# Where a router chain runs, and where row-maximum products stand: two moves at once in a two-layer graph and expert kernel

## The chip, the cores and the metric

One core of a Trainium2 chip runs the whole program. The metric is the device time of one execution in microseconds. TensorE, VectorE, ScalarE, GpSimd and SyncE each work through a queue of their own in program order, and wait for each other by semaphores. Where the text names PE, DVE, ACT, POOL and SP, as the profile does, these are the five in that order.

## The reference

Two layers act on x (2048 rows of 128) and a matrix adj (2048 x 2048). Each layer adds a graph part and an expert part to x:

```
x = x + L0_gnn(layernorm(x), adj)      # tanh-filtered adjacency times projected rows
x = x + L0_ffn(layernorm(x))           # 8 experts, two chosen per row
x = x + L1_gnn(layernorm(x), adj)      # normalised adjacency, elu
x = x + L1_ffn(layernorm(x))           # attention, then 8 experts, two chosen per row
```

The change lies in the last line. It is causal attention with 4 query heads of 32 and 2 key heads, with a residual sum. Then come an RMS norm, router logits for 8 experts, a softmax, the best two experts per row with their weights normalised, and a gated hidden layer of 341 per expert:

```
x = x + softmax(mask(q k^T / sqrt(32))) v wo^T
flat = rmsnorm(x);  probs = softmax(flat router_w^T);  best two, normalised
out += weight_e * ((silu(flat w1_e^T) * (flat w3_e^T)) w2_e^T)
```

## The kernel before, in words

Everything is tiled by 128 rows (16 tiles, TPC = 4 tiles make one of NC = 4 chunks of 512 rows). The graph parts and the first layer's experts end at about 290 us of the profile; they are not touched.

**Attention.** The list `steps` holds, for each chunk c of queries, its 4 diagonal key tiles and then the 4c tiles before them: 4, 8, 12 and 16 steps, numbered within a chunk by a turn, so that (2, 4) is the fifth step of chunk 2. In a step TensorE makes the scores of the next step for four heads (L1620), ScalarE takes exponentials in two pairs of heads (L1184), and TensorE multiplies by the values and, in the last chunk, by ones for the denominators (both L1628). In chunks 0 to 2 GpSimd adds up the exponentials (L911, two additions a step). The scores need the row maxima of the whole chunk first. So during the steps of chunk c TensorE also makes plain products for chunk c + 1 (units "max", L1528, 32, 48 and 64 for chunks 1 to 3), and VectorE reduces each from PSUM to its maximum (L2278). A unit "neg" transposes the finished maxima, VectorE negates them, and SyncE stacks them below the queries by DMA, before the next chunk's first scores can run. Units rotate over three PSUM banks, so TensorE runs at most three units ahead of VectorE.

**Order within a step.** TensorE's loop deals the units of a step among named places. Before: half of them behind the four scores and half behind the value products; in the last step of a chunk all of them between the value products and the denominators.

**The router's chain of a chunk.** When a chunk's attention is done, ScalarE copies denominators and sums out of PSUM (L1213, L1214). The chain that follows is, by units: "dt" transposes the denominators on TensorE and VectorE inverts them; "db" transposes them back and VectorE multiplies; "out" is the output product, and VectorE adds it to the residual (L2293). Then "sq": four squares with row sums on ScalarE (L1151); "ms": VectorE makes the mean square (L2363); GpSimd takes the inverse root (`router_root`, L917); "rows": ScalarE scales four tiles of rows (L1143); "tr": TensorE transposes them (L1554), ScalarE writes the high half (L1134) and VectorE the low half (L2307); "logit": router products and their copy. "rows2" writes a second copy of the rows on ScalarE. The dictionary `chain_units` says at which step each stands. Chunks 0, 1 and 2 have their chains in steps of chunks 1, 2 and 3.

**Route.** Rows of chunks 0 to 2 form group 0, those of chunk 3 group 1. For a group VectorE runs some 43 small operations (`route`: choose the two best, weigh them, rank them with one TensorE unit "rank", place every row). Then GpSimd scatters the rows to slots in memory by indirect DMA (`scatter_rows`, L951), 24 issues for group 0 and 8 for group 1.

**Slots.** 39 slots of 128 rows, each of one expert. For slot k TensorE transposes its rows (L1713), makes both hidden products (L1729) and, two slots later, the output product (L1752). ScalarE and VectorE split the rows into a high and a low half of float16 (`slot_high`, `slot_low`), take silu, multiply, split again and copy the output; GpSimd scatters the output rows. Slots 0 to 16 belong to group 0, slot 17 and later to group 1 and need its rows scattered and loaded. GpSimd's queue has the outputs of slots 0 to 7 (`OUT_FIRST = 8`) ahead of group 1's scatter. The chain of the last chunk and its route are dealt among the first twelve slots, on three engines, by lines such as `if k == 4: unit(("tr", NC - 1))` and by `STEPS_AT`.

## Time and profile before

| what | us |
|---|---|
| median of three runs | 650.14 |
| lowest and highest | 648.53, 653.98 |
| the profiled execution's own time | 650.41 |
| its span, first to last instruction | 648.7 |
| TensorE busy | 517.8 (80%) |
| VectorE busy | 419.4 (65%) |
| ScalarE busy | 323.0 (50%) |
| GpSimd busy | 258.0 (40%) |

The busy shares are means over stages with different limits, so a stage is read by itself. Matmuls overlap in a pipeline, so their sum can pass the length of the stage. The granted clock of TensorE was 0.898 of its full 2.4 GHz over the span.

### The profile page before, as it was taken

To read this page: it belongs to the slowest core of one execution; us is meant where nothing else is said; L and a number is where in the kernel's file an instruction comes from. 1 tells how busy PE (TensorE), PEld (TensorE's weight loads), DVE (VectorE), ACT (ScalarE), POOL (GpSimd) and SP (SyncE) were. 2 spreads that over 40 slices of the span, in tenths; PEclk is the share of its full clock that TensorE was granted. 3 is DMA by queue.
4 is the path that set the end of the run, shared out by engine and by line. 5 is a ranking of instruction groups with operands and counts; after the bars stand their busy time and mean duration, and the time that the engine had idled before them with its cause. 6 is when DMAs were issued, how large, how long until landed. Compare 5 with 4: busy or idle time off the path is not lost.

```text
span 648.7 us, 11781 instructions
## 1 busy us (share of the span) xinstructions
PE 517.8 (80%) x3865; PEld 288.1 (44%) x3865; DVE 419.4 (65%) x998; ACT 323.0 (50%) x563; POOL 258.0 (40%) x284
## 2 busy tenths in 40 slices
PE   2999958799997999877767878879793287648991
PEld 2533324577776454434223324224220047537991
DVE  6898848879999467675946878673150025735664
ACT  0878967569995011101524444663852056425661
POOL 3000014034463223132645759792417504364552
PEclk9999987799999999986975989899897578968996
DMA  8999952001000600119641320003006224338764
GB/s 308 397 422 423 372 185 93 1 18 32 19 17 0 143 0 16 40 47 196 74 116 37 67 55 2 1 0 78 22 6 184 65 73 139 111 106 251 212 196 158
DMA packets 52917, 75.92 MB, mean 117 GB/s; under 512 B 12512, under 2 KB 46352, under 8 KB 48512
## 3 DMA queue, kind: packets, MB, share of 16 engines
q1 hardware_dynamic: 49136, 70.34, 36.3%
q0 software_dynamic: 2272, 4.69, 2.1%
q8 instruction: 30, 0.49, 0.3%
q10 hardware_dynamic: 1456, 0.22, 0.2%
q14 instruction: 23, 0.19, 0.1%
HBM read 61.72 MB, written 11.12 MB: 112 GB/s over the span
## 4 chain that ended last, share of the span: by engine, by line
PE 45%; DVE 11%; issue 7%; ACT 7%; another core or an unknown queue 6%; POOL 3%; DMA 3%; SPq 2%; POOLq 0%; DVEq 0%; ACTq 0%
PE ps L1451 8%; PE ps L1628 6%; PE ps L1379 6%; PE ps L1362 5%; PE ps L1729 4%; DVE A L2278 4%; PE ps L1620 4%; PE ps L1752 3%; PE ps L1528 3%; ACT A L1184 2%; PE ps L1476 1%; POOL G L911 1%; DMA A<-R 1%; DMA A<-slots_in 1%
## 5 line engine op out<-in xcount | busy, mean ns | idle before, releaser
L2278 DVE TENSOR_REDUCE A<-ps 128x1 f32<-128x512 f32 (+3 forms) x160 | 86.5, 601 | 19.4 <-PE ps L1528 18.5
L1184 ACT ACTIVATE A<-ps 128x1024 f32<-128x1024 f32 (+3 forms) x80 | 67.3, 889 | 59.7 <-PE ps L1620 33.4
L911 POOL TENSOR_TENSOR G<-G,A 128x1024 f32<-128x1024 f32 (+3 forms) x40 | 74.3, 1884 | 30.3 <-ACT A L1184 30.0
L1620 PE MATMUL ps<-A 97*128 97x512 f16 (+3 forms) x160 | 47.5, 396 | 31.0 <-ACT A L1184 28.5
L1451 PE MATMUL ps<-A,G 128*128 128x512 f32 x128 | 60.1, 601 | 0.0
L1285 PE MATMUL ps<-R,G 128*128 128x512 f32 x128 | 59.2, 605 | 0.9 <-DVE G L1830 0.8
L1528 PE MATMUL ps<-A 96*128 96x512 f16 (+3 forms) x160 | 52.1, 390 | 7.1 <-DVE A L2278 4.8
L1379 PE MATMUL ps<-R 128*128 128x128 f16 x768 | 50.5, 225 | 7.0 <-DVE x L1950 4.4
L1379 PEld LDWEIGHTS ps<-R 128*128 128x128 f16 x768 | 47.5, 101 | 14.5 <-issue 5.2
L1729 PE MATMUL ps<-A 128*128 128x128 f16 (+1 forms) x702 | 49.9, 228 | 2.7 <-issue 2.7
L1047 ACT ACTIVATE R<-ps,b 128x512 f32<-128x512 f32 x64 | 43.9, 686 | 16.1 <-PE ps L1362 9.5
L1932 DVE SCALAR_TENSOR_TENSOR R<-R 128x512 f16<-128x512 f32 x64 | 47.9, 774 | 5.6 <-ACT R L1049 5.1
L2398 DVE SCALAR_TENSOR_TENSOR A<-ps,A 128x128 f16<-128x128 f32 x39 | 11.2, 287 | 57.4 <-ACT A L1174 51.4
L1362 PE MATMUL ps<-G,R 128*128 128x512 f16 x192 | 48.2, 388 | 0.0
L1729 PEld LDWEIGHTS ps<-A 128*128 128x128 f16 (+1 forms) x702 | 44.9, 106 | 4.4 <-issue 3.5
L793 POOL TENSOR_TENSOR rstd<-ve,neg_half 128x4 f32<-128x4 f32 x8 | 8.2, 1028 | 95.3 <-DVE ve L1794 95.3
L1049 ACT ACTIVATE R<-ps,b1s 128x512 f16<-128x512 f32 x64 | 44.0, 687 | 0.0
L951 POOL DMA_INDIRECT slots_in<-R,A x32 | 32.3, 1008 | 29.2 <-DVE A L2163 16.3
L1628 PE MATMUL ps<-A 128*32 128x512 f32 (+3 forms) x320 | 43.7, 623 | 0.0
L1620 PEld LDWEIGHTS ps<-A 97*128 97x128 f16 x160 | 15.4, 108 | 57.4 <-ACT A L1184 42.3
L1752 PE MATMUL ps<-A 128*128 (+1 forms) x351 | 36.0, 231 | 5.7 <-issue 3.8
L808 POOL TENSOR_TENSOR R<-R,factor 128x256 f32<-128x256 f32 (+1 forms) x28 | 19.3, 697 | 50.8 <-PE ps L1379 30.7
(291 smaller groups left out, 967.5 us busy)
## 6 DMA issues: line engine op xcount, KB each, us to landing
A<-in_adj_t SPq DMA_DIRECT2D x16, 1024.0 KB, 17.5
A<-w_split SPq DMA_DIRECT2D x39, 341.0 KB
R<-in_adj_in SPq DMA_DIRECT2D x7, 1024.0 KB, 7.2
xn<-in_adj_in SPq DMA_DIRECT2D x5, 1024.0 KB, 12.9
xT<-in_adj_in SPq DMA_DIRECT2D x4, 1024.0 KB, 13.1
A<-in_f_w SPq DMA_DIRECT2D x16, 170.5 KB
w_split<-A SPq DMA_DIRECT2D x8, 341.0 KB, 5.0
slots_in<-R SPq DMA_DIRECT2D x1, 2496.0 KB, 18.4
```

The costliest lines, as they stand in the source:

```text
L911: pool.tensor_tensor(total, total, probabilities(n, pair)[:, :, t0:CW], ALU.add).then_inc(s_sum, 1)
L1184: act.activation(probabilities(n, pair)[:, :, t0:CW], ps[:, 2 * pair:2 * pair + 2, t0:CW], ACT.Exp, scale=1.0 / (SQ * SQ * float(HD) ** 0. ...
L1285: last = pe.matmul(ps[:, c, :], G[:, j, :], fbuf[:, j % FB, CW * c:CW * c + CW], start=(j == 0), stop=(j == NT - 1))
L1362: last = pe.matmul(ps[:, H_BANKS[u % 4], :], w[:, s, P * k:P * k + P], a[:, CW * g:CW * g + CW], start=(n == 0), stop=(n == 2))
L1379: last = pe.matmul(ps[:, 2 + gg % 2, P * q:P * q + P], a[:, gg % 4, k, P * q:P * q + P], w[:, s, k, :], start=(n == 0), stop=(n == 3 * K0 ...
L1451: last = pe.matmul(ps[:, c % 2, :], G[:, j, :], A[:, j, CW * c:CW * c + CW], start=(j == 0 and c > 0), stop=(j == NT - 1), skip_group_chec ...
L1528: last = pe.matmul(ps[:, bank, 0:width], queries(t // TPC, h)[0:KQ, P * (t % TPC):P * (t % TPC) + P], keys(b, h // (NH // NKV))[0:KQ, 0:wi ...
L1620: last = pe.matmul(ps[:, h, t0:CW], keys(j // TPC, h // (NH // NKV))[0:KQ + 1, P * (j % TPC):P * (j % TPC) + P], queries(c, h)[0:KQ + 1, t ...
L1628: last = pe.matmul(ps[HD * h:HD * h + HD, bank, t0:CW], weights(h), source(h // 2)[:, h % 2, t0:CW], start=start, stop=stop, skip_group_ch ...
L1729: last = pe.matmul(ps[0:w, bank + n % 2, P * k:P * k + P], w13[n % WB][:, part, o:o + w], a, start=i == 0, stop=i == 2, skip_group_check=True)
L1752: last = pe.matmul(ps[:, Y_BANK + n % 2, 0:P], a[0:r, P * k:P * k + P], w2[0:r, bass.ds(e, 1), o:o + D].rearrange("p a d -> p (a d)"), sta ...
L2278: dve.reduce_max(pm[:, h, t % TPC, b:b + 1], ps[:, bank, 0:width], AX_X).then_inc(s_rmf, 1)
```

## The change

Two things change. First, the chains. For chunks 0 to 2 the squares, the scaled rows and the high half leave ScalarE: VectorE takes mean and variance of each row with bn_stats and bn_aggr and makes the mean square from them (`row_statistics`, unit "stats"), scales the rows itself (`router_rows`) and writes both halves of the transposed rows. The chain of chunk 1 moves for the most part from the steps of chunk 2 to the first steps of chunk 3, where it runs beside that of chunk 2; GpSimd's root for it moves behind two steps of weight splitting. The last chunk's chain up to the scaled rows moves in front of slot 0 on all engines (there ScalarE keeps the squares and the high half), and its transpose, logits and route stand four slots earlier. Second, the places of units within a step: a third of them between the second and third scores, a third ahead of the value products, a third behind them; in the last step of a chunk the first unit stands ahead of the value products.

```diff
--- before.py
+++ after.py
@@ -496,12 +496,12 @@
...
-        chain_units = {(1, 1): [("dt", 0)], (1, 2): [("db", 0)], (1, 3): [("out", 0)], (1, 4): [("sq", 0), ("ms", 0)],
+        chain_units = {(1, 1): [("dt", 0)], (1, 2): [("db", 0)], (1, 3): [("out", 0), ("stats", 0)],
                        (1, 6): [("rows", 0)], (1, 7): [("tr", 0), ("rows2", 0)],
-                       (2, 0): [("logit", 0)], (2, 1): [("dt", 1)], (2, 2): [("db", 1)], (2, 3): [("out", 1)],
-                       (2, 4): [("sq", 1), ("ms", 1)], (2, 6): [("rows", 1)], (2, 7): [("tr", 1)], (2, 8): [("rows2", 1), ("logit", 1)],
-                       (3, 0): [("dt", 2)], (3, 1): [("db", 2)], (3, 2): [("out", 2), ("sq", 2), ("ms", 2)], (3, 3): [("rows", 2)],
-                       (3, 4): [("tr", 2)], (3, 5): [("logit", 2), ("choose", 0), ("rows2", 2)], (3, 6): [("exp", 0)],
+                       (2, 0): [("logit", 0)], (2, 7): [("dt", 1)], (2, 8): [("db", 1)],
+                       (3, 0): [("dt", 2), ("out", 1), ("db", 2)], (3, 1): [("out", 2), ("stats", 1), ("stats", 2)],
+                       (3, 2): [("rows", 1), ("rows", 2)], (3, 4): [("tr", 1), ("tr", 2)],
+                       (3, 5): [("logit", 1), ("logit", 2), ("choose", 0), ("rows2", 1), ("rows2", 2)], (3, 6): [("exp", 0)],
@@ -567,8 +567,8 @@
...
         LOW_AT = {(0, 1): 0, (0, 2): 1, (1, 0): 2, (1, 2): 3, (1, 5): 4}
-        STEPS_AT = {6: (0, 7), 7: (7, CHOSEN), 8: (CHOSEN, WEIGHED), 9: (WEIGHED, 31), 10: (31, POSITIONED[1]),
-                    11: (POSITIONED[1], ROUTE_STEPS[1])}
+        STEPS_AT = {2: (0, 5), 3: (5, CHOSEN), 4: (CHOSEN, WEIGHED), 5: (WEIGHED, 31), 6: (31, POSITIONED[1]),
+                    7: (POSITIONED[1], ROUTE_STEPS[1])}
@@ -938,8 +938,8 @@
...
                     low_weights(LOW_AT[(c, turn)])
-                if (c, turn) in ((1, 5), (2, 5)):
-                    router_root(c - 1)
+                if (c, turn) == (1, 5):
+                    router_root(0)
@@ -962,6 +962,7 @@
...
             low_weights(6)
+            router_root(1)
@@ -1133,18 +1134,18 @@
...
-            def router_rows(c, which):
-                if which == 0:
-                    act.wait_ge(s_r2, c + 1)
-                if (c, which) == (0, 0):
+            def second_router_rows(c):
+                act.wait_ge(s_r2, c + 1)
+                if c == 0:
...
                 for t in range(TPC * c, TPC * c + TPC):
-                    last = act.activation(row_of(which, t)[:, 0:D], xn[:, t, :], ACT.Copy, scale=rd[:, t:t + 1])
-                last.then_inc(s_fn2 if which else s_fn, 1)
-            def row_squares(c):
+                    last = act.activation(second_rows[:, t, 0:D], xn[:, t, :], ACT.Copy, scale=rd[:, t:t + 1])
+                last.then_inc(s_fn2, 1)
+            def row_squares():
+                c = NC - 1
@@ -1184,24 +1185,18 @@
...
                 for what in units_at[(c, j)]:
-                    if what[0] == "tr":
-                        high_of_rows(what[1])
...
                                        scale=SX).then_inc(s_thi, 1)
-                    if what[0] == "rows":
-                        router_rows(what[1], 0)
                     if what[0] == "rows2":
-                        router_rows(what[1], 1)
+                        second_router_rows(what[1])
...
                         high_keys(what[1])
-                    if what[0] == "sq":
-                        row_squares(what[1])
@@ -1233,17 +1228,14 @@
...
+            row_squares()
...
             for k in range(SLOTS):
+                if k == 1:
+                    high_of_rows(NC - 1)
...
                     slot_high(k + 1)
-                if k == 2:
-                    row_squares(NC - 1)
                 if k == 3:
-                    router_rows(NC - 1, 0)
-                if k == 5:
-                    high_of_rows(NC - 1)
-                if k == 7:
@@ -1677,18 +1669,18 @@
...
                 if ends:
-                    among = {"ones": 1}
-                    order = ["values", "ones", 0, 1, 2, 3]
+                    among = {"first": 1, "ones": len(todo)}
+                    order = ["first", "values", "ones", 0, 1, 2, 3]
                 elif step[0] < NC - 1:
-                    among = {"values": 1, "end": 2}
-                    order = [0, 1, 2, 3, "values", "end"]
+                    among = {"middle": 1, "values": 2, "end": 3}
+                    order = [0, 1, "middle", 2, 3, "values", "end"]
...
                     if part in among:
-                        upto = min(len(todo), -(-len(todo) * among[part] // len(among)))
+                        upto = min(len(todo), among[part] if ends else -(-len(todo) * among[part] // len(among)))
@@ -1696,7 +1688,7 @@
...
                         denominators(n)
-                    elif part != "end" and n + 1 < len(steps):
+                    elif part in range(NH) and n + 1 < len(steps):
@@ -1755,23 +1747,19 @@
...
+            for what in ("dt", "db", "out"):
+                unit((what, NC - 1))
...
                     slot_transpose(k + 1)
-                if k == 0:
-                    unit(("dt", NC - 1))
...
                 if k == 0:
-                    unit(("db", NC - 1))
+                    unit(("tr", NC - 1))
                 if k == 1:
-                    unit(("out", NC - 1))
+                    unit(("logit", NC - 1))
                 if k == 4:
-                    unit(("tr", NC - 1))
-                if k == 5:
-                    unit(("logit", NC - 1))
-                if k == 8:
@@ -2299,11 +2287,16 @@
...
                     dve.tensor_tensor(yT[:, c, :], ps[:, bank, :], o_sb[c], ALU.mult).then_inc(s_rmf, 1)
-                elif what[0] == "ms":
-                    mean_square(what[1])
+                elif what[0] == "stats":
+                    row_statistics(what[1])
+                elif what[0] == "rows":
+                    router_rows(what[1])
...
                     c = what[1]
-                    dve.wait_ge(s_thi, NC + c + 1)
+                    if c < NC - 1:
+                        chain(dve.tensor_scalar(th[:, CW * c:CW * c + CW], ps[:, bank, :], SX, None, ALU.mult))
+                    else:
+                        dve.wait_ge(s_thi, NC + 1)
@@ -2356,10 +2349,30 @@
...
+            def router_rows(c):
+                dve.wait_ge(s_r2, c + 1)
+                for t in range(TPC * c, TPC * c + TPC):
+                    last = dve.tensor_scalar(first_rows[:, t, 0:D], xn[:, t, :], rd[:, t:t + 1], None, ALU.mult)
+                last.then_inc(s_fn, 1)
+            def row_statistics(c):
+                w = slice(TPC * c, TPC * c + TPC)
+                for t in range(TPC * c, TPC * c + TPC):
+                    last = dve.bn_stats(bst[:, t, :], xn[:, t, :])
+                chain(last)
+                for t in range(TPC * c, TPC * c + TPC):
+                    last = dve.bn_aggr(mv[:, t, :], bst[:, t, :])
+                chain(last)
+                chain(dve.tensor_tensor(ve[:, w], mv[:, w, 0], mv[:, w, 0], ALU.mult))
+                dve.scalar_tensor_tensor(out=ve[:, w], in0=ve[:, w], scalar=EPS_RMS, in1=mv[:, w, 1], op0=ALU.add,
+                                         op1=ALU.add).then_inc(s_ms, 1)
...
                 w = slice(TPC * g, TPC * g + TPC)
-                dve.wait_ge(s_squares, SQUARES + g + 1)
+                dve.wait_ge(s_squares, SQUARES + 1)
@@ -2407,25 +2420,21 @@
...
+            for what in ("dt", "db", "out"):
+                unit((what, NC - 1))
+            mean_square(NC - 1)
+            router_rows(NC - 1)
...
                     hidden(k - 1)
-                if k == 0:
-                    unit(("dt", NC - 1))
...
                     slot_low(k + 1)
-                if k == 0:
-                    unit(("db", NC - 1))
-                if k == 1:
-                    unit(("out", NC - 1))
...
                     low_hidden(k - 1)
+                if k == 1:
+                    unit(("tr", NC - 1))
                 if k == 2:
-                    mean_square(NC - 1)
-                if k == 5:
-                    unit(("tr", NC - 1))
-                if k == 6:
```

## Rows read from the trace of the kernel before

**Rows 1.** Busy time in stretches: length, busy us of five engines, granted clock, DMA share, GB/s.
```profile
335.60:389.50 53.90, 43.52 (x245) 17.08 (x243) 38.67 (x65) 24.03 (x46) 32.97 (x22) 0.82 0.26 61
389.50:445.50 56.00, 47.04 (x316) 17.39 (x313) 40.54 (x74) 30.17 (x52) 47.28 (x27) 0.97 0.02 6
...
518.40:527.30 8.90, 7.78 (x37) 1.61 (x37) 0.00 (x0) 3.88 (x4) 0.00 (x0) 0.57 0.37 103
...
588.00:628.00 40.00, 39.95 (x563) 36.41 (x562) 26.38 (x60) 26.70 (x80) 20.93 (x20) 0.96 0.73 214
```

**Rows 2.** Waits from 389.5 to 445.5: total us, times, longest us.
```profile
DVE A L2278 <- PE ps L1528: 12.2, 10, 3.1
...
ACT xT L1134 <- PE ps L1554: 4.7, 1, 4.7
...
ACT A L1151 <- DVE xn L2293: 3.0, 1, 3.0
```

**Rows 3.** Groups on VectorE, 348.3 to 385.6: busy us, mean ns, idle before.
```profile
L2278 DVE TENSOR_REDUCE A<-ps 128x1 f32<-128x512 f32 (+3 forms) x48 | 26.6, 614 | 3.3 <-PE ps L1528 3.0
L2363 DVE TENSOR_SCALAR ve<-sm 128x4 f32<-128x4 f32 x1 | 1.8, 1765 | 0.0
```

**Rows 4.** Timeline of VectorE: start us, us, line and operation, idle before.
```profile
314.74 0.86 DVE L1789 BATCH_NORM_STATS2 bst<-x 128x6 f32<-128x128 f32 x4
315.63 0.38 DVE L1792 BATCH_NORM_AGGREGATE mv<-bst 128x2 f32<-128x6 f32 x4
316.05 0.56 DVE L1794 TENSOR_SCALAR ve<-mv 128x4 f32<-128x4 f32 x1
316.53 0.68 DVE L2342 TENSOR_TENSOR A<-A 128x512 f16<-128x512 f32 x1
...
325.82 1.12 DVE L2062 TENSOR_SCALAR R<-x,mv,rd 128x128 f32<-128x128 f32 x4
...
391.01 3.28 DVE L2278 TENSOR_REDUCE A<-ps 128x1 f32<-128x512 f32 x6 [3.10 <-PE ps L1528]
...
440.79 0.22 DVE L2283 TENSOR_REDUCE A<-A 128x16 f32<-128x64 f32 x1
...
468.17 0.25 DVE L2228 TENSOR_REDUCE sm<-R 128x12 f32<-128x96 f32 x1
```

**Rows 5.** Timeline of GpSimd.
```profile
432.68 4.66 POOL L911 TENSOR_TENSOR G<-G,A 128x1024 f32<-128x1024 f32 x2 [0.63 <-ACT A L1184]
...
483.81 1.27 POOL L951 DMA_INDIRECT slots_in<-R,A  x1 [16.29 <-DVE A L2163]
...
513.66 0.98 POOL L951 DMA_INDIRECT slots_in<-R,A  x1 [0.30 <-issue]
...
536.62 1.04 POOL L917 TENSOR_TENSOR rd<-ve,neg_half 128x4 f32<-128x4 f32 x1 [21.98 <-DVE ve L2363]
...
564.89 0.97 POOL L951 DMA_INDIRECT slots_in<-R,A  x1 [3.81 <-DVE A L2108]
```

**Rows 6.** Timeline of ScalarE.
```profile
445.46 0.66 ACT L1184 ACTIVATE A<-ps 128x256 f32<-128x256 f32 x2 [0.17 <-PE ps L1620]
...
498.75 1.02 ACT L1184 ACTIVATE A<-ps 128x1024 f32<-128x1024 f32 x1 [10.07 <-remote]
...
518.44 1.94 ACT L1184 ACTIVATE A<-ps 128x1024 f32<-128x1024 f32 x2 [15.18 <-remote]
...
534.17 0.31 ACT L1151 ACTIVATE A<-xn 128x128 f32<-128x128 f32 x1 [0.34 <-DVE xn L2293]
```

**Rows 7.** Timeline of TensorE in the slots.
```profile
529.15 1.17 PE L1729 MATMUL ps<-A 128*128 128x128 f16 x18
...
537.73 1.17 PE L1729 MATMUL ps<-A 128*128 128x128 f16 x18
...
546.27 1.88 PE L1729 MATMUL ps<-A 128*128 128x128 f16 x18
...
587.58 0.47 PE L1713 MATMUL ps<-ident,A 128*128 128x128 f32 x1 [2.90 <-DMA A<-slots_in]
```

## The prediction, made before the changed kernel was run

> **What bounds the kernel now.** I read the table of stages first, then the waits of the last two maximum stages, then single rows of each engine. Before 290 us nothing is changed. The stages from there are attention chunk 0 to 3, then the expert slots.
>
> In attention chunk 2 (389.5 to 445.5) VectorE is busy 40.54 of 56.00 us and TensorE 47.04 with overlaps [rows 1]. Neither is full. VectorE has nothing to reduce for 12.2 us, all of it waiting for row-maximum products [rows 2]. The reader should see why: ScalarE stands in its queue for the chain of chunk 1, 4.7 us for the transposed rows (L1134) and 3.0 us for the residual sum (L1151) [rows 2]; the exponentials behind it are late, TensorE waits for them, and the products behind those are late too. So this stage is bounded by a queue order, not by an engine. In chunk 1 VectorE is the bound: the 48 maxima of the loaded part take 26.6 us and their idle time is only 3.3 us [rows 3].
>
> Chunk 3 (from 445.46 [rows 6]) makes no maxima. There the route of chunks 0 to 2 sets the time: VectorE begins it at 468.17 [rows 4], and at 483.81 GpSimd begins 24 scatters of 1.28 us, the last at 513.66 [rows 5]. During them ScalarE waits 10.07 us and 15.18 us for something that the profile calls remote [rows 6]. TensorE's products for those exponentials are short and were already issued, so I take the burst itself to hold up the signals, from about 5 us after its first scatter to about 4 us after its last. 13 of the 16 steps have their exponentials by then (two operations of L1184 each); the other three follow from 518.44 at a granted clock of 0.57, until 527.3 [rows 1, 6].
>
> From 527.3 the 39 slots run. Their floor is TensorE: 39.95 us of products in the 40 us from 588 [rows 1], and 563 products at 27 to 28 a slot make one slot in 1.93 us. But the first 16 slots take 58.7 us (529.15 to 587.85, behind the row at 587.58 [rows 7]) instead of 31. They carry the last chunk's chain and route, and slot 17 waits for the second scatter, which begins at 564.89 [rows 5, 7].
>
> The profiled execution took 650.41 us, its span 648.7, so 1.7 us lie around it; the median of three runs is 650.14. I sum against 648.7 and add 1.7. What a measurement here can tell from no change is about 1%, 6.5 us.
>
> **The change part by part.**
>
> *Chunk 0.* No chain work changes. The products are dealt in thirds instead of halves. Its end waits over 4 us for the stacked row maxima, so a microsecond of reordering is hidden. Zero, between -1 and +1.
>
> *Chunk 1, VectorE.* Out goes the mean square, here 1.77 us although the same operation takes 0.16 elsewhere, since it waited out a GpSimd addition [rows 3]. In come: statistics, four bn_stats in 0.86 and four bn_aggr in 0.38 [rows 4] and two small operations of about 0.17, together 1.6; router rows, four tensor_scalar in 1.12 [rows 4]; the high half of the transposed rows, 0.7 (512 columns from PSUM, as the other such operations). The rows stand behind the last maximum, so the maxima do not wait for them, but the negated maxima do, 0.6 us. Half of the 3.3 us of idle time should go with thirds. At the end of a chunk the transposed maxima now stand ahead of the value products, so the denominators come 1 us later when the maxima are late. Sum: -1.8 +1.6 +0.6 -1.6 +1.0 = 0, and -3 to +3 for what GpSimd does to it.
>
> *The shared port.* The row at 316.05 shows a tensor_scalar of four columns taking 0.56 us under a GpSimd addition instead of 0.17; the bn_stats at 314.74 ran at 0.86 us under the same additions, and the tensor_tensor at 316.53 with two SBUF inputs took 0.68, its usual time [rows 4]. So rows price only the tensor_scalar operations as exposed: each may wait out an addition, 4.66/2 = 2.33 us [rows 5]. In chunk 1 the router rows come after GpSimd's last addition of the chunk, so I take none, with 2 x 2.33 as the far end.
> The Trainium skill's "GPSIMD Engine Reference", section "Key points", says that GpSimd shares its SBUF interfaces with VectorE and contends with two-port operations and with operations that have two SBUF inputs. By that rule the two small operations of the statistics would be exposed as well, another 2 x 2.33; the row at 316.53 speaks against that half of it.
>
> *Chunk 2.* VectorE loses the residual sum, low half, mean square and one logit copy, some 1.7 us; transposed and broadcast denominators stay, moved to steps 7 and 8. ScalarE loses four squares with their accumulators (1.3), four rows (1.28), the high half (0.6), both waits above and one for GpSimd's root. The maxima ran from 391.01 to 440.79 [rows 4]: 49.8 us, of which about 40.3 busy and 9.4 waiting. Without the 1.7, and with 3.5 of waiting left (bounds 1 and 7), they end at 391 + 38.6 + 3.5 = 433.1. From there to the first exponential of chunk 3 it was 4.7 us (440.79 to 445.46 [rows 4, 6]); with the value products behind the maxima it becomes 5.6, so 438.7. GpSimd does not forbid it: seven pairs of additions at 4.66, from 398.8 on, end at 431.5, where they now end at 437.3 (432.68 + 4.66 [rows 5]); its root moves out. Gain 6.5 us, bounds 3 and 9.
>
> *Chunk 3.* Here the chains of chunks 1 and 2 now run together on VectorE. Counted from the chunk's first exponential, R: dt, out and db products end at R+4.2, the second residual sum at R+6.9, statistics of both (2 x 1.6) at R+10.5, GpSimd's two roots (1.04 each [rows 5]) at R+12, the rows of both (2 x 1.12) at R+13.5 or up to 3 us later, since GpSimd then adds its three residuals. Transposes, high and low halves (1.4 each) and logits follow at steps 4 and 5; the route begins near R+19.5, where it now begins at R+22.7 (468.17 - 445.46 [rows 4, 6]). ScalarE no longer waits for the chain, so TensorE reaches the rank product some 4.5 us sooner. The burst needs both; I take 4.4 us sooner, bounds 1 and 6. On GpSimd the moved root stands behind two low-weight steps (4.7 us, done by R) and ahead of the residuals and the last low weights, which have 15 us to spare. SyncE's queue issues the same transfers in the same order.
>
> *The burst.* 24 scatters and their waits stay. If 13 steps again have their exponentials when it bites, attention ends 43.5 us after the first scatter, as now (527.3 - 483.81). One step more or less is 3 us either way.
>
> *In front of slot 0.* Now slot 0's hidden product starts at 529.15 and the chain is spread over slots 0 to 4 [rows 7]. In the new order copies, dt, db, out and the residual sum take until about 6.4 us after the last denominators, squares 1.3 (the four begin at 534.17 now, right behind the sum [rows 6]), mean square 0.2, root 1.04 [rows 5], rows 1.1 plus up to 1.2 while GpSimd adds the last residual, low half 0.3: slot 0 starts at about +12 instead of +1.9. TensorE works some 3 of these 12 us; it left such a pause at 0.57 of its clock before [rows 1], so slot 0 is some 1 us dearer.
> The transposes, logits and route then hang on slots four earlier (0, 1, 2 to 7 for 4, 5, 6 to 11). At 537.73, +10.4, slot 4 started [rows 7]: the new slot 0 stands about where old slot 4 stood, 1.6 us later, and what follows is lighter by two output products; old slot 6 came at 546.27 [rows 7], new slot 2 about then or a little sooner. So the second route is done about 2 us sooner on the clock of this stage, with four fewer slots made.
> These four slots (7.7 us) are covered by what the old order waited for: the second scatter. In the code it also stands behind output 7 (OUT_FIRST). Output 7 now comes after the route and sets it: about 42 us after attention's end, against 37.6 (564.89 - 527.3 [rows 5]). Its eight scatters, the hold-up behind them and the load put slot 17's transpose some 3 us later than the 60.3 us of now (587.58 [rows 7]). Bounds: 0 if the burst holds slots less, +10 (the whole front) if nothing covers. I take +3. The 23 slots behind it are as before.
>
> Sum: 648.7 - 6.5 - 4.4 + 3.0 = 640.8, and 1.7 around it: **642.5 us**.
>
> **The rivals.**
> *The port (slower).* Router rows and small operations in chunks 1 and 3 each wait out additions: 2 x 2.33 for the rows and as much for the statistics in chunk 1, 3 us for the rows under the residuals in chunk 3. For: the mean square at 1.77 and the row at 316.05 [rows 3, 4]. Against: the rows fall where GpSimd mostly has nothing. It decides if the rows of chunk 1 start before that chunk's last addition ends. 642.5 + 9.3 + 3 = about 654.8, slower by 0.7%. This is also what the skill's rule above would give if all of it held.
> *The front is paid in full (no change).* The second scatter hangs on output 7 and every microsecond ahead of slot 0 passes through, +10 instead of +3. For: OUT_FIRST is unchanged. Against: slot 17 waited 2.90 us for its rows, and the slots ahead of it were held. 649.5.
> *The burst finds more done (faster).* If ScalarE, free of the chain, is two steps further when the burst bites, 6 us of cold steps go: 636.5. Against: the burst moves with them.
> *It gains nothing in chunk 2.* If VectorE's wait is the three banks' and not ScalarE's queue, thirds give back only 1 to 2 us: 647.5.
>
> **How the numbers follow.** Forecast 0.50 (637 to 648 by its own bounds), port 0.14, front in full 0.14, burst finds more 0.14, nothing in chunk 2 0.08. Eight in ten lie between 633 and 654: below lie half of the fastest cases, above the port in full. Faster by over 1% (under 643.6): 0.35 of the forecast's 0.50 and 0.13 of the burst case, 0.48. Slower by over 1% (over 656.6): half of the port case, a third of the front case where both meet, and 0.02 unforeseen, 0.14. Within: 0.38.
>
> **What would show it.** Chunk 2: VectorE's wait for L1528 falls from 12.2 to about 4 us and the first exponential of chunk 3 comes near 439. Chunk 3: the first scatter comes near 473, 34 us behind it, with ScalarE held twice again. Tail: slot 0 about 12 us behind the last denominators, group 1's scatter behind output 7, slot 17's transpose some 63 us behind. Wrong if tensor_scalar rows (router_rows) run over 3 us a chunk, if attention has under 12 steps when the burst bites, or if slot 17 comes more than 66 us after attention's end.

## The result, and the profile after

The changed kernel takes **661.61 us** (median of ten runs, 657.57 to 666.92), the kernel before in the same comparison 651.6. The ratio is 1.0151, 95% interval 1.0100 to 1.0201: slower by 1.5%. The prediction was 642.5 with a range to 654: wrong in sign and outside the range. The profiled execution of the changed kernel has a span of 662.7 us, 14.0 more than that of before.

I cut both spans at six events: the first exponential of chunks 0, 1, 2 and 3, the last exponential (that of the last pair of heads, "last pair" below), and slot 17's transpose, where the slots of the second scatter begin.

| stage | before | after | difference | predicted |
|---|---|---|---|---|
| up to chunk 0 | 291.28 | 293.70 | +2.4 | 0 |
| chunk 0 | 44.31 | 44.66 | +0.3 | 0 |
| chunk 1 | 53.87 | 56.29 | +2.4 | 0 |
| chunk 2 | 56.00 | 58.24 | +2.2 | -6.5 |
| chunk 3 up to the last pair | 76.05 | 72.52 | -3.5 | -4.4 |
| last pair to slot 17 | 66.07 | 76.67 | +10.6 | +3.0 |
| slot 17 to the end | 61.09 | 60.58 | -0.5 | 0 |

The first line is no effect of the change: that code is the same in all kernels below, and it ended between 290.2 and 295.2 us in their profiles. The medians differ by 10.0 us and these two profiles by 14.0, so the stages show somewhat more than the loss. Two lines are far from the forecast: chunk 2, where a gain should stand, and the way to slot 17.

The stages of the changed kernel (length, busy us of TensorE, its weight loads, VectorE, ScalarE and GpSimd, then granted clock, DMA share, GB/s):
```profile
338.36:394.65 56.29, 41.67 (x245) 15.94 (x243) 43.94 (x79) 21.31 (x32) 34.21 (x23) 0.86 0.25 58
394.65:452.89 58.24, 45.08 (x289) 16.14 (x289) 48.48 (x70) 26.72 (x36) 46.13 (x26) 0.88 0.02 7
...
532.00:552.00 20.00, 12.58 (x103) 11.51 (x104) 8.86 (x24) 6.22 (x19) 2.89 (x3) 0.59 0.13 36
```
Against [rows 1], VectorE's busy time in chunk 2 rose from 40.5 to 48.5 although work was taken from it. Its waits in that chunk say who suffered (total us, times, longest us):
```profile
ACT A L1185 <- PE ps L1612: 25.8, 12, 10.7
...
PE ps L1520 <- DVE A L2285: 10.2, 1, 10.2
...
DVE A L2266 <- PE ps L1520: 5.5, 7, 2.6
```
The last line answers to [rows 2]: VectorE's wait for row-maximum products did fall, from 12.2 to 5.5. But one wait of 10.2 us is new, TensorE's for line 2285. VectorE's timeline there (start, length, line and operation):
```profile
423.49 0.25 DVE L2284 RECIPROCAL sm<-ps 128x16 f32<-128x16 f32 x1
423.77 10.66 DVE L2285 COPY A<-sm 128x512 f32<-128x512 f32 x1
434.36 1.27 DVE L2266 TENSOR_REDUCE A<-ps 128x1 f32<-128x512 f32 x2
```
and GpSimd's:
```profile
396.74 37.41 POOL L911 TENSOR_TENSOR G<-G,A 128x256 f32<-128x256 f32 x19
437.09 2.35 POOL L911 TENSOR_TENSOR G<-G,A 128x1024 f32<-128x1024 f32 x1 [2.94 <-ACT A L1185]
```
The copy spreads the reciprocals of chunk 1's denominators, the unit that the change moved from step 1 to step 7. (The unit belongs to step 7; when VectorE reached it, ScalarE had done step 8, and one expectation below counts by ScalarE, step 9.) Here it ended at 434.43, and GpSimd's run of 19 additions without a break at 434.15. In chunk 3, with GpSimd idle, the same copy takes 0.43 us.

In chunk 1 two operations of four columns stand between the statistics and the next maximum:
```profile
369.62 1.86 DVE L2368 TENSOR_TENSOR ve<-mv 128x4 f32<-128x4 f32 x1
371.51 2.27 DVE L2369 SCALAR_TENSOR_TENSOR ve<-ve,mv 128x4 f32<-128x4 f32 x1
```
In chunk 3 the same two take 0.16 each. In the tail, the queue of GpSimd and the list of positions from VectorE (the last row is VectorE's):
```profile
576.86 1.07 POOL L958 DMA_INDIRECT slots_out<-A,G  x1 [1.64 <-ACT A L1229]
578.23 0.97 POOL L951 DMA_INDIRECT slots_in<-R,A  x1 [0.30 <-issue]
```
```profile
567.50 0.17 DVE L2096 CAST A<-A 128x8 int32<-128x8 f32 x1
```
The positions were written at 567.7 and the second scatter began at 578.23, behind output 7; before, it waited for the positions alone, 3.81 us [rows 5].

### The profile page after: what moved, and what is told of

The parts are those of the page before. It is cut to its first block, busy times and chain, and to the rows that moved or that the text cites. A ratio compares the mean times of both kernels' runs of the same rounds, so it can differ in the third digit from the quotient of the medians.

```text
span 662.7 us, 11778 instructions
## 1 busy us (share of the span) xinstructions
PE 522.1 (79%) x3865; PEld 292.6 (44%) x3865; DVE 446.9 (67%) x1044; ACT 315.0 (48%) x520; POOL 258.6 (39%) x284
## 3 DMA queue, kind: packets, MB, share of 16 engines
HBM read 61.72 MB, written 11.12 MB: 110 GB/s over the span
## 4 chain that ended last, share of the span: by engine, by line
PE 49%; DVE 17%; issue 6%; another core or an unknown queue 4%; ACT 3%; DMA 2%; SPq 1%; POOL 0%; POOLq 0%; DVEq 0%; ACTq 0%
PE ps L1443 8%; PE ps L1721 6%; PE ps L1620 6%; DVE A L2266 6%; PE ps L1371 5%; PE ps L1354 5%; PE ps L1744 4%; PE ps L1520 3%; PE ps L1612 3%; DVE A L2285 2%; PE ps L1468 2%; PE ps L1705 1%; ACT A L1185 1%; PE ps L1541 1%
## 5 line engine op out<-in xcount | busy, mean ns | idle before, releaser
L911 POOL TENSOR_TENSOR G<-G,A 128x1024 f32<-128x1024 f32 (+3 forms) x40 | 73.9, 1879 | 26.7 <-ACT A L1185 26.6
L1520 PE MATMUL ps<-A 96*128 96x512 f16 (+3 forms) x160 | 56.0, 393 | 22.8 <-DVE A L2285 11.0
L1443 PE MATMUL ps<-A,G 128*128 128x512 f32 x128 | 62.2, 618 | 0.0
L1721 PE MATMUL ps<-A 128*128 128x128 f16 (+1 forms) x702 | 53.5, 237 | 7.5 <-issue 7.5
L1371 PE MATMUL ps<-R 128*128 128x128 f16 x768 | 48.7, 220 | 6.3 <-DVE x L1938 4.2
L1721 PEld LDWEIGHTS ps<-A 128*128 128x128 f16 (+1 forms) x702 | 48.6, 112 | 8.5 <-issue 8.0
L1371 PEld LDWEIGHTS ps<-R 128*128 128x128 f16 x768 | 45.7, 98 | 14.2 <-issue 5.4
L1354 PE MATMUL ps<-G,R 128*128 128x512 f16 x192 | 51.0, 406 | 0.0
L1620 PE MATMUL ps<-A 128*32 128x512 f32 (+3 forms) x320 | 43.4, 618 | 0.0
L808 POOL TENSOR_TENSOR R<-R,factor 128x256 f32<-128x256 f32 (+1 forms) x28 | 21.6, 779 | 48.7 <-PE ps L1371 28.7
L1520 PEld LDWEIGHTS ps<-A 96*128 96x128 f16 x160 | 15.9, 103 | 55.9 <-DVE A L2266 32.3
L1806 DVE SCALAR_TENSOR_TENSOR R<-A 128x2048 f32<-128x2048 f32 x16 | 36.5, 2284 | 0.9 <-issue 0.9
## 6 DMA issues: line engine op xcount, KB each, us to landing
xT<-in_adj_in SPq DMA_DIRECT2D x4, 1024.0 KB, 12.6
```

The lines of the kernel that those rows point to most:

```text
L911: pool.tensor_tensor(total, total, probabilities(n, pair)[:, :, t0:CW], ALU.add).then_inc(s_sum, 1)
L1354: last = pe.matmul(ps[:, H_BANKS[u % 4], :], w[:, s, P * k:P * k + P], a[:, CW * g:CW * g + CW], start=(n == 0), stop=(n == 2))
L1371: last = pe.matmul(ps[:, 2 + gg % 2, P * q:P * q + P], a[:, gg % 4, k, P * q:P * q + P], w[:, s, k, :], start=(n == 0), stop=(n == 3 * K0 ...
L1443: last = pe.matmul(ps[:, c % 2, :], G[:, j, :], A[:, j, CW * c:CW * c + CW], start=(j == 0 and c > 0), stop=(j == NT - 1), skip_group_chec ...
L1520: last = pe.matmul(ps[:, bank, 0:width], queries(t // TPC, h)[0:KQ, P * (t % TPC):P * (t % TPC) + P], keys(b, h // (NH // NKV))[0:KQ, 0:wi ...
L1620: last = pe.matmul(ps[HD * h:HD * h + HD, bank, t0:CW], weights(h), source(h // 2)[:, h % 2, t0:CW], start=start, stop=stop, skip_group_ch ...
```

## The experiments

Each ratio is to the kernel before on the same chip; the kernel before took 653.6 to 656.0 us there (651.6 in the comparison above). Stages in us as above, from one profile each:

| kernel | chunk 1 | chunk 2 | chunk 3 | last pair to slot 17 | rest | ratio (95%) |
|---|---|---|---|---|---|---|
| before | 53.9 | 56.0 | 76.0 | 66.1 | 61.1 | 1 |
| after | 56.3 | 58.2 | 72.5 | 76.7 | 60.6 | 1.0151 (1.0100 to 1.0201) |
| e_direct | 57.4 | 50.9 | 74.3 | 78.0 | 60.6 | 1.0095 (1.0064 to 1.0127) |
| e_oldtail | 55.9 | 58.1 | 72.6 | 66.3 | 67.8 | 1.0005 (0.9973 to 1.0038) |
| e_front | 53.9 | 55.8 | 75.6 | 73.2 | 61.3 | 1.0091 (1.0055 to 1.0127) |
| e_thirds | 52.7 | 55.5 | 75.9 | 65.4 | 67.6 | 0.9955 (0.9922 to 0.9988) |
| e_fewadds | 55.4 | 45.8 | 72.5 | 73.9 | 61.3 | 0.9940 (0.9903 to 0.9978) |
| e_out4 | 57.2 | 58.6 | 72.6 | 72.3 | 61.4 | 1.0101 (1.0057 to 1.0145) |
| e_best2 | 50.4 | 46.0 | 71.0 | 67.4 | 62.4 | 0.9767 (0.9732 to 0.9801) |
| e_best3 | 52.2 | 46.0 | 71.0 | 71.9 | 61.1 | 0.9787 (0.9730 to 0.9845) |
| e_halves | 51.4 | 45.9 | 71.0 | 66.0 | 66.7 | 0.9739 (0.9679 to 0.9799) |
| e_stt | 55.2 | 46.0 | 72.6 | 73.9 | 61.1 | 0.9891 (0.9854 to 0.9928) |

**The copy replaced by a reciprocal of 512 columns from PSUM** (e_direct).
```
-chain(dve.reciprocal(inverse, ps[..., 0]))
-dve.tensor_copy(inverse_rows, inverse.broadcast)
+dve.reciprocal(inverse_rows, ps[:, bank, :])
```


> The changed kernel, in which the reciprocal of the transposed denominators writes its 512 columns straight from PSUM, for all chunks, and the copy behind it (10.66 us in step 9 of chunk 2, under an unbroken run of GpSimd additions) is gone. Theory A, the copy was held by GpSimd's run of additions: the reciprocal takes under 1 us wherever it stands, chunk 2 falls from 58.2 us to about 50, and the time from 662 to about 654. Rival B, something else in that step held VectorE (a wait or a buffer) and the copy only bore the time: the reciprocal in its place takes over 5 us or another row does, chunk 2 stays within 2 us of 58.2, and the time at about 661.


Chunk 2 fell to 50.9, so theory A holds there. A and B were both wrong on the reciprocal itself: it takes 3.35 us with GpSimd at work and without, far more than the 0.25 of 16 columns. The ratio came down by 0.6 points, not the 8 us expected, and its interval overlaps that of the changed kernel; each of the four reciprocals takes 3.35 us, one of them ahead of slot 0.

**Additions cut** (e_fewadds), while the copy stays where it was. This kernel leaves out most terms of chunk 2's denominators.
```
+w = slice(t0, t0 + 1 if c == 2 and turn >= 4 else CW)
-pool.tensor_tensor(total, total, probabilities(n, pair)[:, :, t0:CW], ALU.add)
+pool.tensor_tensor(total, total, probabilities(n, pair)[:, :, w], ALU.add)
```


> The changed kernel, in which GpSimd's additions of chunk 2 from step 4 on add one column instead of 256 to 1024, so its denominators lack most of their terms; the copy of the reciprocals stands where it stood. Theory A, the copy waited for a pause in GpSimd's additions: it takes 0.4 to 0.5 us instead of 10.66, chunk 2 falls from 58.2 to about 48, the time to about 652. Rival B, its place or its destination held it: it still takes about 10 us and the time stays at 661.


```profile
424.87 0.43 DVE L2286 COPY A<-sm 128x512 f32<-128x512 f32 x1
```
Same instruction, same step, same destination: 0.43 us without the additions, and chunk 2 in 45.8. Theory A holds, B is out. The stage's row (GpSimd, the fifth busy time, works 20.7 us):
```profile
395.74:441.50 45.76, 42.71 (x289) 15.40 (x289) 38.17 (x70) 26.59 (x35) 20.71 (x26) 1.00 0.03 8
```

**The repair that costs little** (e_stt): an operation with one input from PSUM and one from SBUF.
```
-dve.tensor_copy(inverse_rows, inverse.broadcast)
+dve.scalar_tensor_tensor(inverse_rows, in0=ps, scalar=0.0, in1=inverse.broadcast, mult, add)
```


> The changed kernel with one repair alone: the reciprocals are spread by an operation that reads PSUM and one SBUF input, in place of the copy. Theory A: that operation takes 0.7 us at its place, chunk 2 46 to 48 us where the changed kernel took 58.2, and the ratio falls from 1.015 to about 0.998, since the rest of the change (chunk 1, the tail) still costs. Rival: the other operations of chunk 2 are held instead, chunk 2 over 54 us, the ratio over 1.008.


```profile
420.53 0.69 DVE L2285 SCALAR_TENSOR_TENSOR A<-ps,sm 128x512 f32<-128x512 f32 x1
```
GpSimd's additions in that chunk:
```profile
393.49 39.79 POOL L911 TENSOR_TENSOR G<-G,A 128x256 f32<-128x256 f32 x20
```
The operation took 0.69 us in the middle of 20 additions without a break, and chunk 2 took 46.0 us. VectorE's wait for row-maximum products in that chunk, against 12.2 before:
```profile
DVE A L2266 <- PE ps L1520: 3.7, 5, 2.6
```
With this alone the change is faster than the kernel before by 1.1%: the copy cost the changed kernel 2.6 points, more than its whole loss. The ratio is lower than the 0.998 expected.

**The tail put back** (e_oldtail), and **put in alone** (e_front).
```
 e_oldtail: after, slots 0 to 11 as in before   (dt db out tr logit at slots 0 0 1 5 6, route at 6 to 11)
 e_front:   before, slots 0 to 11 as in after   (dt db out squares rows ahead of slot 0, route at 2 to 7)
```


> The changed kernel with the order of the kernel before from slot 0 on: the last chunk's chain and the second route spread over slots 0 to 11 again. Theory A, the chain in front of slot 0 is paid in full: from the last pair of exponentials to the end it takes about 130 us, as before, where the changed kernel takes 140; the time falls by 10 to about 652. Rival B, the tail is longer because of what precedes it (a later burst, a lower clock): it stays over 137 us and the time over 658. Rival C, my prediction's +3: 3 us come back, 659.

> The kernel before, with only the last part of the change: the last chunk's chain in front of slot 0, the second route at slots 2 to 7. Theory A, paid in full: 10 us slower, about 661 (ratio 1.015). Rival C, my prediction's +3, covered by what slot 17 waits for: about 654 (ratio 1.005). With the attention chunks unchanged up to the last one, their rows should agree with those of before within 1.5 us each.


Slot 17 comes 66.3 us behind the last pair with the old order and 73.2 with the new one alone, 76.7 in the changed kernel. Putting it back took 1.5 points off the ratio, 9.5 us; putting it in alone cost 0.9, 6 us. So theory A is right in the changed kernel. Alone, the ratio lies between the two theories, and its interval (1.0055 to 1.0127) leaves out both 1.005 and 1.015; the stage is 7.1 us longer, which is not my +3 either.

**Output 7 out of the way** (e_out4).
```
-OUT_FIRST = 8
+OUT_FIRST = 4
```


> The changed kernel with OUT_FIRST 4 instead of 8: GpSimd's second eight scatters stand behind output 3 and not output 7. Their positions were ready at 567.7, and output 7 let them start at 578.2. Theory A, the front of slot 0 is paid through output 7: they start at about 568, slot 17 comes 8 to 10 us sooner, the time falls to about 653. Rival B, the front is paid by its own length and the eight scatters hold the slots wherever they stand: slot 17 comes at most 3 us sooner, the time at 658 or more.


The scatter then started at 569.48, 41.8 us behind the last pair instead of 52.8, but slot 17 came only 4.3 us sooner (72.3 for 76.7). Neither theory: output 7 is less than half of the front's price, and the ratio (1.0101) is not told apart from the changed kernel's. With OUT_FIRST 8 slot 17 comes 22.7 to 24.5 us behind the first of these scatters; here 30.5, still waiting for its rows. The trace shows what held their load. In SyncE's queue it stands behind the weights of slot 20 (`if n == FIRST + 3`), which wait for the hidden products of slot 14 (`wait_ge(s_h3, n - WB + 1)`, WB = 6). Slot 14's hidden products:
```profile
593.32 1.17 PE L1721 MATMUL ps<-A 128*128 128x128 f16 x18
```
the load:
```profile
596.24 1.44 SPq L743 DMA_DIRECT2D A<-slots_in  x3
```
and slot 17's transpose:
```profile
599.99 0.47 PE L1705 MATMUL ps<-ident,A 128*128 128x128 f32 x1 [2.67 <-DMA A<-slots_in]
```
The last of the eight scatters had ended at 580.1, 16 us ahead of the load, and slot 14's products at 594.5, 1.8 us ahead of it. In all seven profiles with the new tail the load begins 1.4 to 1.8 us behind slot 14's products, in the eleven with the old one 3.3 to 4.5 us behind. When the eight scatters began, 12 slots had their hidden products in the kernel before, 11 in the changed kernel and 8 here, and in each only two more came while they ran. So starting the scatter sooner leaves more slots to make behind it. No run moved the load in its queue.

**The three places alone** (e_thirds).
```
-order = [0, 1, 2, 3, "values", "end"]           (products dealt in halves)
+order = [0, 1, "middle", 2, 3, "values", "end"] (in thirds)
```


> The kernel before, with only the row-maximum products dealt in three places of a step (and the transposed maxima ahead of the value products at a chunk's end). Theory A, the wait in chunk 2 is ScalarE's queue: VectorE's wait for those products stays at 9 to 12 us and the time between 648 and 651 (ratio 0.997 to 1.000). Rival D, the wait is the order of the products: it falls under 6 us, and chunk 2 from 56 to 50; the time to about 644 (ratio 0.99).


VectorE's wait for the products in chunk 2:
```profile
DVE A L2278 <- PE ps L1528: 8.9, 8, 2.7
```
Theory A, though a little under its 9 to 12: chunk 2 is 55.5, chunk 1 1.1 shorter, the time 0.45% lower.

**All repairs** (e_best2: old tail; e_best3: new tail with OUT_FIRST 4; e_halves: e_best2 with halves).
```
 chain_units: stats of chunk 0 -> sq, ms on ScalarE, as in before
-dve.tensor_copy(inverse_rows, ...)
+dve.scalar_tensor_tensor(inverse_rows, in0=ps, ...)
+pool.wait_ge(s_fn, NC - 1)    (ahead of GpSimd's residuals)
```


> The changed kernel with the order of before from slot 0 on, and three repairs: chunk 0's chain on ScalarE again as before; the reciprocals spread by an operation that reads PSUM and one SBUF input, in place of the copy; GpSimd's three residual additions wait until VectorE's router rows are done. Theory A (GpSimd holds VectorE's copies, rows and small operations): chunk 1 about 53 us (56.3 in the changed kernel), chunk 2 about 49 (58.2), the first scatter 31 us behind the first exponential of chunk 3 (34.8), tail as before; ratio 0.977, about 636. Rival B, the operation in place of the copy is held as the copy was, and the rows as they were: chunk 2 at 58, ratio 1.00. Rival E, the burst of scatters bites earlier and gives chunk 3 back: chunk 3 stays at 72 to 73, ratio 0.984.

> As the one before, but with the changed kernel's tail (the chain in front of slot 0) and OUT_FIRST 4. Theory A of the run with OUT_FIRST 4: the tail is as long as that of before, 127 us from the last exponential on, and the ratio 0.977 to 0.98. Rival B: the front is paid by its own length, the tail 6 to 10 us longer, ratio 0.99.

> The kernel with the three repairs and the old tail (ratio 0.9767), but with the row-maximum products dealt in halves as before the change. Theory A, the wait in chunk 2 was ScalarE's queue, so thirds add little: chunk 2 stays within 2 us of 46.0, since GpSimd's additions fill it, chunk 1 1 to 2 us longer (51 to 54), ratio 0.977 to 0.982. Rival D, thirds were needed for the gain in chunk 2: chunk 2 at 50 or more, ratio above 0.985.


e_best2 gave 0.9767 where 0.977 was expected, in part by luck: chunks 1 and 2 came 2.6 and 3.0 us shorter than expected, the way to the first scatter and the tail 2.3 and 2.6 us longer. The rows of its chunks 1 to 3:
```profile
337.41:387.83 50.42, 41.43 (x245) 15.71 (x243) 37.57 (x65) 23.99 (x45) 33.69 (x23) 0.88 0.28 65
387.83:433.86 46.03, 42.67 (x289) 15.39 (x289) 38.43 (x70) 26.71 (x35) 45.77 (x26) 1.00 0.02 6
433.86:504.82 70.96, 48.90 (x384) 17.22 (x388) 21.22 (x84) 32.13 (x45) 32.28 (x32) 0.84 0.32 88
```
In chunk 2 GpSimd is busy 45.77 of 46.03 us, yet it is not the bound: with its additions cut the stage took 45.8 (e_fewadds). VectorE is nearer to one: it has 38.4 us of work in the stage, and from its first maximum to its last it waits about 1 us. TensorE's granted clock was 1.00, against 0.88 in the changed kernel. The first scatter came 33.3 us behind chunk 3's first exponential, not 31: the rows ran at 0.87 for four (5.17 in the changed kernel, under GpSimd's residuals), but 1.6 us reached the scatter, where 3.8 were expected. Halves instead of thirds change nothing that can be told (the intervals overlap widely, chunk 2 is equal), so thirds carry no part of the gain in chunk 2. e_best3 pays 4.5 us to slot 17 and is not slower than e_best2 by more than the interval. Its ratio is that of its theory A, but its tail is not: from the last pair to the end it takes 133.0 us, where 127 was expected.

**When is a copy held for a whole run?** Before the change the same copy, in step 1, took 1.18 us. So copies were added to e_best2, of values that nobody reads, at the steps named (1 to 6 in e_probe, one step in each of the others; one execution of each kernel).
```
+for turn in (...):
+    chain_units.setdefault((2, turn), []).insert(0, ("probe", turn))
+chain(dve.tensor_copy(inverse_rows, inverse.broadcast))      (VectorE, unit "probe")
```


> The kernel with the three repairs and the old tail, and in each of the steps 1 to 6 of chunk 2 one more copy like the one that took 10.66 us, of values that nobody reads. It runs beside GpSimd's additions, which follow each other without a break in that chunk. Theory A, a copy is let in only where GpSimd's additions pause: the first copy takes over 5 us, as long as GpSimd has additions queued, and ends within 0.5 us of the end of a run of additions, like those behind it. Rival F, a copy is let in at the end of the addition that runs: each takes at most 2.6 us, and the 10.66 came of something else in that step.


Theory A failed: the six took 0.46, 0.84, 1.35, 1.12, 1.20 and 1.07 us, each ending where one addition ends. Chunk 2 took 53.7 us. So a long run of additions is not enough.


> The kernel with the three repairs and the old tail, with one more copy, of values that nobody reads, in step 5 of chunk 2 alone. GpSimd's additions there lag 3.0 to 4.4 us behind their exponentials (1.3 to 1.9 additions of 2.35 us). Theory G, a copy is held for the run once GpSimd has two or more additions ready, and goes in at the end of one addition while it has fewer: under 2.6 us here. Rival H, one copy alone is held for the run wherever it stands (the short ones were short since each let GpSimd fall less far behind): over 5 us.

> As the run before, the copy in step 6, where the additions lag 4.7 to 6.1 us (2.0 to 2.6 additions). Theory G: on its edge, from 2 us up to over 5. Rival F, every copy goes in at the end of one addition and the 10.66 us came of something that only that step of the changed kernel has: under 2.6 us.

> As the run before, the copy in step 7, ahead of the reciprocal, where the copy of the changed kernel stood; the additions lag 5.6 to 7.0 us (2.4 to 3.0 additions). Theory G: over 8 us, ending where GpSimd has run out of additions, and chunk 2 over 52 us. Rival F: under 2.6 us, and chunk 2 at 46 to 47.


One copy alone took 11.12, 12.04 and 10.97 us, and chunk 2 58 to 61. The number that theory G gave for step 5 was wrong, and F is out. What sets them apart is a count, at the copy's start, of the additions behind the running one whose exponentials had ended: two, three and three here, three in the changed kernel, e_oldtail and e_out4 (10.66, 10.71, 10.65); one in each of the six, none in before, e_front and e_thirds (1.18, 1.15, 2.03). That rule was then put to a test of its own:


> The kernel with the three repairs and the old tail, with one more copy, of values that nobody reads, in step 3 of chunk 2 alone, about 15 us behind the chunk's first exponential. There GpSimd's running addition should have one more ready behind it (its second pair's), the next step's exponential being still 0.5 to 1 us off. Theory J, a copy is held for the run only if two further additions are ready when it comes: under 2.6 us here, chunk 2 at 46 to 47. Rival H, one copy alone is held wherever it stands: over 5 us.

> As the run before, the copy in step 4, about 18 us behind the chunk's first exponential, where both additions of the next step should be ready behind the running one. Theory J: held until GpSimd runs out of additions, over 7 us, chunk 2 over 54. Rival K, the place decides and only steps 5 to 7 are held: under 2.6 us.


Step 3, ScalarE's exponentials, VectorE's copy, GpSimd's running addition:
```profile
397.95 1.94 ACT L1196 ACTIVATE A<-ps 128x1024 f32<-128x1024 f32 x2 [1.07 <-PE ps L1632]
...
402.12 1.92 ACT L1196 ACTIVATE A<-ps 128x1024 f32<-128x1024 f32 x2
```
```profile
401.93 2.18 DVE L2317 COPY A<-sm 128x512 f32<-128x512 f32 x1
```
```profile
401.49 2.34 POOL L913 TENSOR_TENSOR G<-G,A 128x1024 f32<-128x1024 f32 x1
```
The running addition is that of the first of the pair at 397.95, one is ready behind it, the next pair begins after the copy: in at the end of the addition, 2.18 us. Step 4:
```profile
398.25 1.93 ACT L1196 ACTIVATE A<-ps 128x1024 f32<-128x1024 f32 x2
401.15 1.94 ACT L1196 ACTIVATE A<-ps 128x1024 f32<-128x1024 f32 x2 [0.97 <-PE ps L1632]
```
```profile
401.70 10.07 DVE L2317 COPY A<-sm 128x512 f32<-128x512 f32 x1
```
```profile
399.95 11.54 POOL L913 TENSOR_TENSOR G<-G,A 128x1024 f32<-128x1024 f32 x5
417.99 2.36 POOL L913 TENSOR_TENSOR G<-G,A 128x1024 f32<-128x1024 f32 x1 [6.50 <-ACT A L1196]
```
Here the running addition belongs to the pair before that of 398.25, both of which are ready: the copy was held for 10.07 us, until the five additions were done and GpSimd waited for ScalarE. Theory J holds for the copies; H and K are out. Chunk 2 took 49.5 and 58.4 us, where 46 to 47 and over 54 were expected, so the stage loses more than the copy's own time; why stays open. While VectorE is held, the maxima, the products behind them and ScalarE's exponentials stop, so GpSimd gets nothing new: the hold lasts as long as its backlog.

## Why the prediction was wrong

- **Which wait bounds chunk 2: right, its size too small.** Without the copy's hold (e_stt) VectorE's wait fell from 12.2 to 3.7 (said about 4), thirds alone left it at 8.9, and the stage takes 46.0 us, 10.0 less than before, where I said 6.5, outside my bounds of 3 to 9. I had left 3.5 us of waiting between the maxima; it is about 1. That ScalarE's queue caused the wait fits this; no run moved ScalarE's part of the chain without VectorE's.
- **Chunk 2, the moved denominators: this step failed first.** I wrote "transposed and broadcast denominators stay, moved to steps 7 and 8" and gave it no price. The copy cost 10.7 us there. My own gain made it so: with ScalarE ahead, GpSimd is 5.6 to 7.0 us behind its exponentials in step 7, while before the change it still waited for them at 432.68 (0.63 us [rows 5]). I checked that GpSimd's end did not forbid the gain, not what its backlog does to VectorE.
- **The shared port: failed.** I took operations with two SBUF inputs as not exposed, from the row at 316.53 [rows 4]. That was a misreading: the row ahead of it, at 316.05, waited for the addition's end, so this one began at the end, between two additions. The Trainium skill's "GPSIMD Engine Reference", section "Key points", had it right: contention with two-port operations and with two SBUF inputs. The rows agree, 1.86 and 2.27 us for two operations of 0.16. Without the mean square's 1.77 that went [rows 3], they are 2.4 us more on VectorE. Chunk 1 grew by 2.4 as well, but the two figures need not be one, as thirds alone shorten it by 1.1. With chunk 0's chain back on ScalarE it takes 50.4 to 52.2 us (e_best2, e_best3, e_halves), against 55.2 in e_stt.
 The Trainium skill's "SBUF — State Buffer", section "SBUF: two separate sides", calls the pair of ports an exclusive lock, held for the whole instruction by whoever starts first. That gives the 1 to 2 us of a copy that waits out one addition; the measured 10 to 12 us, over five or six additions in a row, go beyond it, and the measurement decides.
- **The port rival was nearest in sign, not in place.** It had 9.3 us in chunk 1 and 3 in chunk 3, none in chunk 2. The rows of chunk 1 did not wait (0.87 for four); four rows of chunk 3 did (5.17, 4.3 more than alone).
- **Chunk 3 and the burst: right.** First scatter 34.8 us behind the chunk's first exponential (said 34), last pair 3.5 us sooner in its stage (said 4.4).
- **In front of slot 0: the start right, the cover wrong; this step failed too.** Slot 0 began 12.6 us behind the last denominators (530.56), said 12. But that four slots "are covered by what the old order waited for" failed: the term +3.0 measured +10.6 (+11.2 from attention's end), past its bound of +10. Slot 17 waits for two things, and both hang on the slots made. One is the scatter, behind output 7: the positions were written 42 us behind the last pair, and before they let the scatter start 43.4 behind it (564.89 [rows 5]), but output 7, which I had at +42, came at +46.3 (576.86), and the scatter began 9.4 us later than before, counted from the last pair. The stretch from 532 to 552, with slots 0 to 2 in it, had a granted clock of 0.59 (the first slots before, 527.3 to 547, had 0.99), and route steps stood between these slots on VectorE; I take that for the reason. The other is the load, behind slot 20's weights and so behind slot 14, which my sum did not have. OUT_FIRST 4 takes the first away and gives back 4.3 us; 4.5 to 6.3 are left (e_best3 against e_best2, e_out4 against before), with the load right behind slot 14's products in both.
- **Size of the errors.** Without the copy's hold the ratio is 0.989, 1.1% faster, close to my 642.5; that is luck, as two errors cancel there, a larger gain in chunk 2 and a larger loss in the tail. Two of my three signs of being wrong came in the changed kernel: rows of 5.17 us in chunk 3 (over 3), and slot 17 71.5 us behind attention's end (over 66).

## What to carry to other kernels

Before moving a VectorE copy from SBUF to SBUF, look not at whether GpSimd is busy but at how far it lags behind its inputs at that point, after your own gain. Where it has work queued, an operation that reads one of its inputs from PSUM went through here. And a chain put ahead of a pipeline is covered only if the late resource waits for nothing else that the chain delays; follow each queue, those of the loads too, to the thing that stands ahead.

## What the runs showed of the hardware

- A copy of 512 fp32 columns, SBUF to SBUF, beside GpSimd additions: 0.43 us alone; at most 2.2 when none or one further addition was ready; 10.07 to 12.04, until GpSimd ran out, when two or three were (seven of seven, all in chunk 2). Operations of 128 columns went in at each addition's end though more stood in GpSimd's queue (the rows under three residuals: about 1.3 each), and two of 4 columns waited out one addition each (1.86 and 2.27). Whether form or length makes the difference was not tried.
- VectorE's reciprocal of 512 columns took 3.35 us, of 16 columns 0.25.
- From slot 17 to the end the same code took 60.6 to 62.4 us in some profiles and 66.0 to 68.5 in others, with slots of about 2.0 and of 2.2 to 2.7 us alternating in the latter. All the longer ones have the old tail (eight of eleven such profiles); none of seven with the new one. What sets it stays open; it is why tails are compared up to slot 17. In e_oldtail's own profile it takes back 7.2 of the 10.4 us gained up to slot 17, while its ratio shows 9.5. It may also be part of why e_best3 is no slower than e_best2.
